# VectorE scales the attention probabilities, GpSimd keeps scatters and small sums, and TensorE runs nine unread products at the start

**Profile.** How to read it: one execution, slowest core, us unless ns; L and a number is a source line. 1 busy time by engine, 2 the same in 40 slices (tenths; PEclk the granted TensorE clock), 3 DMA queues, 4 the chain that set the end, 5 groups by cost and what they waited for, 6 DMA issues and landing times. The chain is left out here.

```text
span 585.3 us, 12538 instructions
## 1 busy us (share of the span) xinstructions
PE 497.2 (85%) x2880; PEld 328.1 (56%) x2881; DVE 314.5 (54%) x933; ACT 304.1 (52%) x947; POOL 261.7 (45%) x276
## 2 busy tenths in 40 slices
PE   6999699788878788770499899999999999999981
PEld 2477477666656566550256455556556556655651
DVE  1045369999999999997132333333333333333320
ACT  2354798887887787741143443444344444434430
POOL 6000034876767776877122444334433433443442
PEclk9999999999999999985699999999999999999996
DMA  8900023434335344324278998897988897988972
GB/s 262 350 1 1 0 91 101 148 114 136 130 104 169 102 145 135 96 77 161 65 118 127 121 143 144 129 136 130 136 126 136 130 137 126 150 134 127 130 106 36
DMA packets 158910, 71.85 MB, mean 123 GB/s; under 512 B 127853, under 2 KB 152098, under 8 KB 158882
## 3 DMA queue, kind: packets, MB, share of 16 engines
q1 hardware_dynamic: 134785, 52.66, 40.4%
q0 software_dynamic: 13296, 18.23, 18.3%
q10 hardware_dynamic: 10800, 0.63, 1.5%
HBM read 18.93 MB, written 24.63 MB: 74 GB/s over the span
## 5 line engine op out<-in xcount | busy, mean ns | idle before, releaser
L928 PE MATMUL ps<-w_hi,a_hi 128*128 x568 | 186.4, 328 | 25.9 <-DMA a_hi<-expert_rows 18.4
L499 POOL DMA_INDIRECT out<-x,note x71 | 110.6, 1557 | 189.1 <-DMA out<-x,note 71.7
L929 PE MATMUL ps<-w_lo,a_hi 128*128 x568 | 186.3, 328 | 0.0
L930 PE MATMUL ps<-w_hi,a_hi 128*128 x568 | 186.1, 328 | 0.0
L851 DVE SCALAR_TENSOR_TENSOR stage<-ps,stage 128x512 f32<-128x512 f32 x71 | 49.1, 691 | 142.0 <-PE ps L930 130.6
L939 PE MATMUL ps<-b_all,pT 128*128 128x264 f32 (+1 forms) x320 | 80.1, 398 | 20.7 <-DVE logit L755 19.8
L609 ACT ACTIVATE stage<-stage 128x512 f16<-128x512 f32 x71 | 44.7, 630 | 98.2 <-DVE stage L851 96.8
L928 PEld LDWEIGHTS ps<-w_hi,a_hi 128*128 128x128 f16 x568 | 55.8, 98 | 67.3 <-issue 31.9
L560 ACT ACTIVATE prob<-ps,bias 128x77 f32<-128x77 f32 x256 | 79.1, 336 | 24.4 <-DVE bias L802 24.2
L606 ACT ACTIVATE stage<-ps 128x512 f32<-128x512 f32 x71 | 42.4, 597 | 79.1 <-PE ps L930 74.3
L939 PEld LDWEIGHTS ps<-b_all,pT 128*128 128x128 f32 x320 | 59.4, 193 | 34.2 <-issue 15.7
(11 more groups left out here) (164 smaller groups left out, 625.6 us busy)
## 6 DMA issues: line engine op xcount, KB each, us to landing
stage<-in_L_ffn_w_kernel SPq DMA_DIRECT2D x16, 512.0 KB, 4.0
x<-in_x SPq DMA_DIRECT2D x4, 1024.0 KB, 9.8
stage<-in_L_ffn_wo_kernel SPq DMA_DIRECT2D x8, 512.0 KB
out<-x SPq DMA_DIRECT2D x32, 128.0 KB, 3.0
expert_rows<-pad SPq DMA_DIRECT2D x11, 136.0 KB, 7.5
a_hi<-expert_rows SPq DMA_TRANSPOSE x71, 4.1
note<-expert_rows ACTq DMA_DIRECT2D x71, 1.0 KB, 3.0
a_hi<-stage SPq DMA_TRANSPOSE x71, 3.5
```

The lines of the kernel that those rows point to most:

```text
L499: nc.gpsimd.indirect_dma_start(out[:, :], bass.IndirectOffsetOnAxis(ap=note_u[:, sl, 1:2], axis=0), yo[:, sl, :], None, compute_op=ALU.add ...
L928: mm(dst, hi, w_hi_, start=first, stop=False)
L929: mm(dst, hi, w_lo_, start=False, stop=False)
L930: return mm(dst, lo, w_hi_, start=False, stop=final)
```

**Starting point.**

| | before |
|---|---|
| median of 3 runs | 584.98 us |
| profiled execution, its own time | 586.99 us |
| its span | 585.3 us |
| setup on TensorE (first product to last f32 product of B) | 4.7 to about 62 us |
| attention stage (last rank product) | to about 267 us |
| first product of the experts | 285.53 us |
| bias (L802) of one even step, of the next odd step, of the next even step | 171.10, 176.08, 183.42 us |
| busy in 170 to 200 us | PE 23.14, DVE 29.39, ACT 23.56, POOL 19.82 us |
| second quarter of x landed (first wait of its statistics ends) | 16.54 us |

**Task.**

```python
x = x + xattn(layernorm(x), ctx, Wq, Wk, Wv, Wo, bo)   # x 4*1024*256, ctx 4*77*192, 8 heads of 64
x = x + ffn(layernorm(x), gate, w0, w1, wo)            # 8 experts, top 2, hidden 512
...
q, k, v = x @ Wq, context @ Wk, context @ Wv
attn = softmax(q k^T * 64**-0.5); out = attn v; return out @ Wo + bo
...
top_k_weights, top_k_indices = top_k(x @ gate, 2); weights = softmax(top_k_weights)
output = sum over the two of weights * ((silu(x @ w0) * (x @ w1)) @ wo)
```

**Modification.** Three things. The multiplication of the probabilities moves from GpSimd to VectorE, into the step of its own tile, behind the reciprocals, the residual sum and the row sums, and ahead of the statistics. VectorE's order is rearranged around it: the routing steps of a pair come before the reciprocals, the bias follows the maximum at once, and the product and sum of the row numbers go behind the bias. On GpSimd the second two scatters of a pair (`pair(7)`) stand at the end of a step. And GpSimd fills `ones` first, on which TensorE runs nine products of 128x512 in f16 whose result nobody reads, ahead of the setup.

```diff
+            nc.gpsimd.memset(ones[:, :], 1.0).then_inc(s["ones_ready"], 1)
             nc.gpsimd.memset(ident[:, :], 0.0)
             nc.gpsimd.memset(before[:, :], 1.0)
-            nc.gpsimd.memset(ones[:, :], 1.0)
...
             def body(i, q, live, pair, part):       # GpSimd
-                if live(-1):
-                    t, sl = i - 1, (q + 1) % 2
-                    pool.wait_ge(s["rtot_ready"], t + 1)
-                    nc.gpsimd.tensor_tensor(
-                        prob[:, sl, 0:HL].rearrange("p (h l) -> p h l", h=H), prob[:, sl, 0:HL].rearrange("p (h l) -> p h l", h=H),
-                        rtot[:, sl, :].unsqueeze(2).to_broadcast([P, H, L]), ALU.mult).then_inc(s["pr_ready"], 1)
                 if pair(4):
...
-                if pair(7):
-                    w, wp = pair(7)
-                    scatter(wp, 1, 0)
-                    scatter(wp, 1, 1)
                 if pair(6):
...
                     scatter(wp, 0, 0)
                     scatter(wp, 0, 1)
+                if pair(7):
+                    w, wp = pair(7)
+                    scatter(wp, 1, 0)
+                    scatter(wp, 1, 1)
...
             def body(i, q, live, pair, part):       # VectorE
...
+                    v.tensor_tensor(chosen[:, wp, :, :, :], iota_e..., arg..., ALU.is_equal).then_inc(s["chosen_ready"], 1)
+                    v.scalar_tensor_tensor(rstd2[:, wp, :], nt2[:, wp, :], 1.5, r2[:, wp, :], ALU.add, ALU.mult).then_inc(s["nt_chain"], 1)
+                    v.tensor_tensor(mask[:, wp, 1:3, :], chosen[:, wp, :, 0, :], chosen[:, wp, :, 1, :], ALU.add).then_inc(s["mask_ready"], 1)
+                if live(0):
+                    t, sl = i, q % 2
+                    dve.wait_ge(s["e_ready"], t + 1)
+                    v.reciprocal(rtot[:, sl, :], tot[:, sl, :]).then_inc(s["rtot_ready"], 1)
                 if live(-2):
                     (residual sum x1 and logit of tile i-2, as before)
                 if pair(5):
                     (row_of and base, as before)
+                if live(0):
+                    t, sl = i, q % 2
+                    dve.wait_ge(s["rtot_ready"], t + 1)
+                    v.tensor_tensor(
+                        prob[:, sl, 0:HL].rearrange("p (h l) -> p h l", h=H), prob[:, sl, 0:HL].rearrange("p (h l) -> p h l", h=H),
+                        rtot[:, sl, :].unsqueeze(2).to_broadcast([P, H, L]), ALU.mult).then_inc(s["pr_ready"], 1)
                 if live(-2):
                     (bn_stats of tile i-2, as before)
+                if live(1):
+                    (max, gx, bias of tile i+1: before they stood behind row_ch and row_at, with bn_aggr between max and gx)
+                if live(-2):
+                    (bn_aggr)
                 if pair(5):
                     (row_ch, row_at)
...
         def _(pe):
             mm, tr = nc.tensor.matmul, nc.tensor.transpose
+
+            pe.wait_ge(s["ones_ready"], 1)
+            for n in range(9):
+                mm(ps[:, 7, :], ones[:, :], ones[:, :].unsqueeze(1).to_broadcast([P, 512 // P, P]), start=True, stop=True)
             pe.wait_ge(s["consts_ready"], 2)
```

More of the change, by code:

```diff
@@ L199, in xattn_moe @@
         FA, FB, FO = 0, 2, 4
-        names = """consts_ready ctx_loaded wk_loaded wq_loaded wv_loaded wo_loaded small_loaded vT_zeroed
+        names = """ones_ready consts_ready ctx_loaded wk_loaded wq_loaded wv_loaded wo_loaded small_loaded vT_zeroed
         setup_done_pe setup_copied setup_hi setup_lo gate_lo gate_c_ready ln1_stats ln1_chain ln1_ve ln1_r0 ln1_act ln1_ready
@@ L468, in body @@
                                             ALU.add).then_inc(s["payload_ready"], 1)
+                if pair(6):
+                    w, wp = pair(6)
                     pool.wait_ge(s["rows_filled"], w + 1)
@@ L719, in body @@
                     v.reciprocal(share[:, wp, :, 0:1].rearrange("p t k -> p (t k)"), one_e[:, wp, :]).then_inc(s["share_ready"], 1)
+                if pair(4):
+                    w, wp = pair(4)
+                    dve.wait_ge(s["max8_ready"], w * 2 + 2)
+                    dve.sem_inc(s["issued_dve"], 1)
+                    for n in range(2):
+                        v.max_index(arg8[:, wp, n, :], max8[:, wp, n, :], logit[:, wp, n, :]).then_inc(s["arg8_ready"], 1)
                 if part(-1):
@@ L726, in body @@
                     w, wp = pair(4)
[L727 to L730, removed]
+                    dve.wait_ge(s["arg8_ready"], w * 2 + 2)
+                    v.tensor_copy(arg[:, wp, :, :], arg8[:, wp, :, 0:TOPK]).then_inc(s["arg_ready"], 1)
+                    dve.wait_ge(s["r2_ready"], w + 1)
+                    v.scalar_tensor_tensor(nt2[:, wp, :], r2[:, wp, :], -0.5, ve2[:, wp, :], ALU.mult, ALU.mult).then_inc(s["nt_chain"], 1)
                     v.tensor_tensor(diff[:, wp, :], max8[:, wp, :, 1:2].rearrange("p t a -> p (t a)"),
                                     max8[:, wp, :, 0:1].rearrange("p t a -> p (t a)"), ALU.subtract).then_inc(s["diff_ready"], 1)
[L733 to L743, removed]
                     dve.wait_ge(s["nt_chain"], w * 3 + 1)
@@ L749, in body @@
                                     arg[:, wp, :, :].unsqueeze(3).to_broadcast([P, 2, TOPK, E]), ALU.is_equal).then_inc(s["chosen_ready"], 1)
+                    dve.wait_ge(s["nt_chain"], w * 3 + 2)
+                    v.scalar_tensor_tensor(rstd2[:, wp, :], nt2[:, wp, :], 1.5, r2[:, wp, :], ALU.add, ALU.mult).then_inc(s["nt_chain"], 1)
+                    dve.wait_ge(s["chosen_ready"], w + 1)
+                    need(dve, s["rank_ready"], w - 1)
+                    v.tensor_tensor(mask[:, wp, 1:3, :], chosen[:, wp, :, 0, :], chosen[:, wp, :, 1, :], ALU.add).then_inc(s["mask_ready"], 1)
[3 more added lines that the diff above has]
+                    v.reciprocal(rtot[:, sl, :], tot[:, sl, :]).then_inc(s["rtot_ready"], 1)
                 if live(-2):
@@ L755, in body @@
                     v.tensor_tensor(logit[:, wp, n, :], ps[:, BY, D:DX], gx[:, (q + 2) % 4, :], ALU.add).then_inc(s["logit_ready"], 1)
[L756 to L762, removed]
                 if pair(5):
@@ L775, in body @@
                     v.bn_stats(stats2[:, sl, :], one(x, t)).then_inc(s["st_ready"], 1)
+                if live(1):
+                    t, sl = i + 1, (q + 1) % 2
+                    scores = ps[:, BS + 2 * sl:BS + 2 * sl + 2, 0:HALF].rearrange("p b (h l) -> p b h l", l=L)
+                    dve.wait_ge(s["scores_ready"], t + 1)
+                    v.tensor_reduce(top[:, sl, :].rearrange("p (b h) -> p b h", b=2), scores, AX.X, ALU.max).then_inc(s["max_ready"], 1)
+                    v.tensor_scalar(gx[:, (q + 1) % 4, :], ps[:, BS + 2 * sl + 1, HALF:HALF + E], std1[:, bass.ds(t, 1)], None, ALU.mult).then_inc(s["gx_ready"], 1)
+                    dve.wait_ge(s["max_ready"], t + 1)
+                    need(dve, s["e_ready"], t - 1)
+                    v.tensor_scalar(bias[:, sl, :], top[:, sl, :], -SCALE / SA, None, ALU.mult).then_inc(s["bias_ready"], 1)
+                if live(-2):
+                    t, sl, wp, n = i - 2, q % 2, (q - 2) // 2 % 2, q % 2
+                    dve.wait_ge(s["st_ready"], t + 1)
+                    dve.sem_inc(s["issued_dve"], 1)
+                    v.bn_aggr(mv2[:, wp, n, :], stats2[:, sl, :]).then_inc(s["mv_ready"], 1)
                 if pair(5):
@@ L780, in body @@
                                     ALU.mult).then_inc(s["row_chain"], 1)
-                if pair(5):
-                    w, wp = pair(5)
                     dve.wait_ge(s["row_chain"], w * 2 + 2)
@@ L786, in body @@
                         v.tensor_reduce(row_at[:, wp, :, :], row_ch[:, wp, :, :, :], AX.X, ALU.add).then_inc(s["rows_ready"], 1)
[L787 to L802, removed]
             attend(dve, body)
```

**Estimate beforehand.** Setup was taken as bound by TensorE, the attention stage by a full VectorE. From 585 us, 15 us (setup) and 11 us (attention) off gave 559 us; predicted 560 us, range 547 to 576 us.

**Effect.** Run time went down by 3.1%.

| | before | after |
|---|---|---|
| median | 583.89 us (4 runs, 582.12 to 586.39) | 565.37 us (4 runs, 563.76 to 570.25) |
| ratio | | 0.9694, 95% interval 0.9619 to 0.9769 |
| traced execution, its own time and span | 586.99, 585.3 us | 570.25, 568.5 us |
| first bias of the attention stage | 67.6 us | 61.6 us |
| last bias (32 tiles) | 250.5 us | 236.1 us |

The kernel became 18.5 us faster. The two traced spans differ by 16.8 us: 6.0 ahead of the first bias, 8.4 between first and last bias (182.9 to 174.5), 0.4 from there to the experts (35.0 to 34.6) and 1.9 in the expert stage, whose code did not change (299.7 to 297.9).

What follows compares the result with a forecast made beforehand.

Steps and rivals of the forecast that it cites:

- GpSimd's multiplication of the probabilities held VectorE up: Attention stage: GpSimd's multiplication and scatters hold up two VectorE instructions (2.28 us against 0.73; 1.70 us), 3 us a pair.
- Size of that term: Attention stage: 12.32 us a pair becomes 11.6, with 1.6 us of multiplication added; over 15 pairs 11 us less.
- Scatters still collide: Attention stage: GpSimd's scatters were expected to go on colliding with VectorE after the multiplication moved; no separate size.
- The products raise the clock before the setup begins: Setup: nine f16 products raise TensorE's clock, f32 work holds it; products A start near 20.5 us, not 35.9; gain 15 us.
- The reading that TensorE had sped up by 35.9 us: Setup: f32 products take 1.32 us up to 35 us, the like product 0.535 us from 35.91 us; early rate 1.2 GHz.
- The price of an early rise: Setup: at the raised rate, work from the context's landing at 4.7 us reaches products A near 20.5 us.
- a wait there for the statistics of x: Setup: statistics of x's second quarter (16.54 us) would stand before the gate's constants once the part up to 35.7 us shrinks.

**Why the prediction was right, and which steps of it failed.**

The forecast was 560 us, 547 to 576; measured were 565.4 us, a ratio of 0.969 (0.962 to 0.977). Direction and range were right, for a sum of 26 us (15 in the setup, 11 in the attention stage) of which 18.5 came. One of the two mechanisms is shown; the other did not work as forecast in any trace with nine products, and that the setup stood 6.0 us earlier in the traces was in part luck.

**Main cause, right: GpSimd's multiplication of the probabilities held VectorE up.** The forecast read 2.28 us for two layernorm instructions and 1.70 us for a product of 32 elements as hold-ups. With the multiplication alone moved to VectorE, in the old order, the stretch from first to last bias of the attention stage (the instruction that prepares a tile's exponentials) went from 182.9 to 174.9 us and the kernel from 585.2 to 569.4 us (ratio 0.975, 0.965 to 0.984), more than the 8.0 us of the stretch explain; with the whole change the stretch takes 174.5 us. With the multiplication put back on GpSimd in the changed kernel the layernorm instruction went from 479 to 1195 ns and the stretch to 177.9 us. The Trainium skill, SBUF — State Buffer, "Who interferes with whom", says that VectorE's second port pair is shared with GpSimd and is locked for a whole instruction, against a VectorE instruction with two inputs in SBUF when GpSimd reads SBUF too, or against one in a two-port mode; the traces agree as far as the wait goes: with the multiplication on GpSimd a layernorm instruction that began at 132.49 us ended at 134.43 us, 0.17 us behind the multiplication, after 1.94 us. Why it was the one to wait is open: its record begins 0.55 us before that of the multiplication (133.04 us).

**Size of that term: too small a pair, too many pairs.** The forecast took 12.32 us a pair down to 11.6, 0.7 us, over 15 pairs: 11 us. Measured were 8.4 us. Over ten pairs in the middle of the stage the time went from 125.7 to 116.0 us, that is from 12.57 to 11.60 us a pair, 0.98 less: the 11.6 was right, and the 12.32 was one of the shorter pairs. But only 11 of the 16 products of row numbers, and 11 of the 32 layernorm instructions, were held up in the kernel before (over 1 us long), while the multiplication was added in all 32 tiles: the steps ahead of and behind those ten pairs went from 57.2 to 58.5 us. In the full pairs VectorE lost 2.65 us of hold-ups and gained 1.58 us of multiplication (forecast: 1.6), 1.07 net, and now waits 3.8 us between 100 and 220 us for ScalarE's exponentials ahead of the reciprocals.

**"Scatters still collide", wrong in the main.** The changed kernel runs the two layernorm instructions in 0.91 us with a scatter beside them, and the median of one is 406 ns (longest 603) in place of 408 (longest 2065). It was the multiplication on GpSimd that held VectorE up for over a microsecond; in the other direction a scatter grew from 0.97 to 1.55 us.

**"The products raise the clock before the setup begins", wrong in every trace with nine.** All three traces with nine products show f32 products at 1.32 us until 20.5 us, and the products A (query and key weights times the context) began at 29.64 us, not 20.5; the first bias came 6.0 us earlier, not 15. Even these 6.0 us are not shown to come from the products: without them, in the changed kernel and in the kernel before with the multiplication moved, the rate rose at 20.7 and 21.0 us and the first bias stood at 61.7 and 62.0 us. The mechanism itself exists: with 24 products the rate doubled near 5 us, after about nine of them, and f32 work kept it for 17 us. Nine end where that rise came. The Trainium skill, TensorE: Matmul & The Clock Gate, "What's actually happening", says that the number of slow products at the start varies from run to run; the traces agree: without unread products the rise came near 21 us in two and near 39 us in two.

**The reading that TensorE had sped up by 35.9 us, wrong.** The forecast compared 1.32 us a product with 8.56/16 = 0.535 us for a "like" product behind 35.91 us and took it for the raised rate. The products A are not alike: they use 64 rows and run two at a time at first. Their instructions still took 717 ns up to 38.8 us and about 420 ns only from 39.6 us; the changed kernel has 419 ns for them at a granted clock of 1.00 and 717 ns at 0.50. So the low rate lasted to about 39.6 us in the kernel before. That there are two rates, and that the early one is the lower, was right; the granted clock was no help, since the view shows 1.00 in the whole slow stretch.

**The price of an early rise, somewhat too high.** The forecast gave the setup's work ahead of the products A 15.8 us at the raised rate (4.7 to 20.5); with 24 products it took 18.1 us (8.16 to 26.28), 2.3 more. It also expected a wait there for the statistics of x; the wait that the trace shows is 0.78 us for a copy of ScalarE.

**What the nine products bring.** Added alone to the kernel before they gave 576.4 us against 585.2 (ratio 0.984, 0.978 to 0.989), and the early fill alone gave 1.000. That they bring time, about 9 us here where the forecast had 15, is shown; how is not. With nine products the traced execution is as slow as without (570.3 us both times), and the others are faster than it, 563.8 to 566.7 us; added to the kernel before, 574.6 to 576.5 us against the traced 579.4. That points at an earlier rise in the executions that were not traced, which no trace can show. Taken out of the changed kernel they cost 0.976 against 0.969, intervals that overlap.

**The new order on VectorE.** The forecast gave it no term of its own. Beside the moved multiplication it brings nothing (174.5 against 174.9 us, and 116.0 us for the ten middle pairs both times); with the multiplication on GpSimd the new order of VectorE and of the scatters brings 5.0 us, as it takes the row numbers out of the multiplication's way. Order and move remove the same hold-up, so they do not add.

**What to carry to other kernels.**

A tiny instruction that lasts over a microsecond is a hold-up: look at what the engine beside it runs. Price moving that work by the hold-ups that it removes, in the steps that have them, less its own time in all steps. Judge TensorE's rate by the duration and spacing of equal products, of the same shape and packed in the same way, and not by the granted clock alone, above all at the start. When a row of warming products is added, look in the trace for the rise: with nine it came 15 us behind the row, with 24 within it. And an untouched part that begins earlier in one trace may be luck; two kernels without the unread products had their first bias within 0.4 us of those with nine.

**What the runs showed of the hardware that was not expected.**

- Dense f32 products kept the lower rate for up to 33 us (from 6.6 to 39.6 us in the kernel before), while f16 products raised it in under 4 us in the one trace with 24 of them, from 1.07 us to about 5 us. With the rate raised, the same f32 products took 0.71 us in place of 1.32.
- The granted clock read 1.00 from the start of every trace, though up to the first rise the same instructions took as long (717 ns) as they did later at a granted clock of 0.50.
- The granted clock of the changed kernel fell to 0.50 from 31 to 34 us and from 58 to 61 us, amid dense work, and the instructions of the products A took 717 ns in place of 419 there. The other traces have such falls between the rise and 80 us too, with the unread products and without them; the trace of before has none until 254 us. What brings this on is open. The windows of TensorE after (window, length, busy, PEclk, DMA share, GB/s):

```profile
29.00:30.00 1.00, 1.00 (x11) 1.00 0.29 87
30.00:31.00 1.00, 1.00 (x10) 0.93 0.00 0
31.00:32.00 1.00, 1.00 (x6) 0.50 0.00 0
...
58.00:59.00 1.00, 1.00 (x7) 0.58 0.00 0
59.00:60.00 1.00, 1.00 (x6) 0.50 0.00 0
```

and its instructions of the products A in work from 31.2 to 33.4 us and from 34.3 to 37 us:

```profile
L910 PE MATMUL ps<-w_hi,w_lo x11: 636/717/848, 30.8 to 33.3; 64*128 64x308 f32 x11
L910 PE MATMUL ps<-w_hi,w_lo x13: 419/420/717, 33.6 to 36.9; 64*128 64x308 f32 x13
```

- The expert stage, the same code in all kernels, took 297.1 to 301.9 us from its first product to the end of the trace.
